# The D x term of a Mamba-2 mixer moves from VectorE to an f32 product on TensorE, under a new written order

## The chip, the cores and the metric

The kernel runs on the 8 cores of one Trainium2 chip. Cores 0 to 3 are one die, cores 4 to 7 the other. The cores don't talk to each other. The metric is the device time of one launch in microseconds (us), which the slowest core sets.

Engines: TensorE (PE; its weight loads are listed as PEld), VectorE (DVE), ScalarE (ACT), GpSimd (POOL), SyncE (SP, which issues the DMAs). Each runs its own instructions in order and waits on semaphores.

## The reference, cut to what matters

```python
x = x + 0.5 * ffn(layernorm(x), w1, w2, w3)          # ternary weights: clip(round(w / mean|w|), -1, 1)
x = x + mixer(layernorm(x))                          # below
x = x + 0.5 * ffn(layernorm(x), w1, w2, w3)
# mixer, 64 heads of 8 channels (512 in all), state of 128
z, xBC, dt = split(x @ W_in * mup)
xBC = silu(conv_b + causal convolution of 4 taps)    # gives x, B and C
dt = softplus(dt + dt_bias); dA = exp(-dt * exp(A_log))
state = state * dA + (dt * x) B^T;  y = state C      # a scan over 2048 tokens
y = y + D * x                                        # D: one number to a head
g = y * silu(z)
out = (g * rsqrt(mean(g*g) + eps) * norm_w) @ W_out
```

The input is 2 batches of 2048 tokens of 256 channels, f32.

## The kernel before

**Tiling.** Each batch is cut into 4 units of 512 tokens, a unit to a core. A core has no message from the cores ahead of it, so it works all units up to its own again: for units 0 to 2 (the light ones) it does the first ffn and as much of the mixer as gives the state at the end of the unit, and for unit 3, its own, everything. A unit has 4 tiles of 128 tokens. Units that a core lacks are zeros, so all cores do the same work.

**Stages.** An opening quantizes the ffn weights (`wsum`, `thr`, `quant`) and starts unit 0; `keep` steps are spare products on TensorE. Then the ffn of units 0 to 3 (`T` transposes, `up`, `sig`, `hid`, `hhi`, `hlo`, `down`, `res`) runs woven with the mixer's front (`t`, `dt`, `c` for the projection of a block of 128 channels, `conv` for its taps on VectorE, `csig` and `silu`, and `X`, `B`, `ds`, `state` of the light units). `decays` are 20 products on TensorE, each followed by an `Exp` on ScalarE (line 983). Then the tile stage works the 4 tiles of the own unit, and the second ffn (units 4 and 5 of the table are the halves of the own unit) ends the kernel.

**The tile stage.** For tile t: `xt` turns x to tokens on partitions (line 1007), `xdt` is dt x, `bg` (1019 to 1024) makes B on tokens and the products of B and C, `yst` (1040), `yoff` (1050) and `diag` (1077) are the three products of y, `tds` (1064) that of the state, `s` (1203) adds it to the state. POOL makes `xu`, `xw`, `sd` and `sum`; VectorE makes `t1` (1176), `t2` (1185), the big mask product `m` (1167) and `y` (1198). `turn` (1088) transposes y back to channels on partitions into the PSUM bank `YT`, `gate` adds `xD`, which is D x (1212, into `yd`), and multiplies with silu(z) (1221, into `g`), ScalarE squares g (`sqr`, 1139), and `out` (1099 and 1103) multiplies with W_out and sums the squares. `ms`, `rs`, `fin` norm the result and add it to x. ScalarE makes `btok` (1111), the 16 small copies `xb` (1121) and, once for all four tiles, `skip`: xD = D x, four copies of 128x512 (1132).

**What sets the order.** The table `ORDER` lists, for each engine, every step in the order in which the engine does it; there is no other scheduler. ScalarE's functions lie in tables: a step with `Sigmoid` after one with `Exp`, or the other way round, is preceded by a table load, which the compiler puts in. PSUM banks go round by a rule that follows the table (`places`). D is constant over a partition: channel c of block q has the factor `dcol[c, q]`.

Of the kernel before, what the change touches and what calls it, by code (L numbers as in the profile page):

```python
# [72 lines left out]
def parsed(text):  # L73
# [1454 lines left out]
```

## Time and profile before

| | us |
|---|---|
| median of 3 runs (255.34 to 258.67) | 257.86 |
| the profiled execution, its own time | 259.78 |
| its span, on its slowest core, 2 | 258.1 |
| spans of the eight cores | 245.8 to 258.1 |
| TensorE busy, of the span | 210.7 (82%) |
| VectorE busy | 188.4 (73%) |
| ScalarE busy | 176.4 (68%) |
| GpSimd busy | 157.1 (61%) |

All rows below are of core 2 in this one execution, unless a row names another core. The 1.7 us between the span and the execution's own time lie outside the engines' work. A timeline row reads: start, length, engine, line, operation, out<-in with shapes, count, and in brackets the idle time of the engine just ahead of it with what ended it. "issue" means that the trace shows nothing that the engine waited for. An f32 product is listed as two matmuls, an f32 transpose as one. Line numbers of the rows are those of the kernel before; the changed kernel's are 12 to 21 higher for the same code.

### The profile page before, as it was taken

What the parts mean: (1) busy time and instruction counts of PE and PEld (TensorE: products, weight loads), DVE (VectorE), ACT (ScalarE), POOL (GpSimd) and SP (SyncE); (2) the same over time, 40 slices, a digit from 0 to 9 for tenths busy, and PEclk for the clock granted to TensorE, in tenths of its full rate; (3) what the DMA queues carried; (4) which work ended last, traced back from release to release, by engine and by line L of the source; (5) the groups of instructions that cost most, each with busy time, mean ns of one, the idle gap of its engine ahead of it and who ended that gap; (6) DMA issues with size and microseconds to landing.
All of it is one profiled execution on the core that took longest, in us unless ns stands there. A gap on an engine that the chain in (4) does not pass through costs nothing.

```text
span 258.1 us, 6135 instructions; the slowest of 8 cores (245.8 to 258.1 us)
## 1 busy us (share of the span) xinstructions
PE 210.7 (82%) x1889; PEld 130.7 (51%) x1889; DVE 188.4 (73%) x440; ACT 176.4 (68%) x339; POOL 157.1 (61%) x172
## 2 busy tenths in 40 slices
PE   0467899899999878687779596879997986989693
PEld 0343466365555555364374243555544656678471
DVE  0399646945899956899889999489679687675423
ACT  0466899999947736873787368899799482634541
POOL 4026687899898968863670427056996893042542
PEclk9999999999999968997999888899998996899998
DMA  5995400000000000000000000000000000000002
GB/s 128 261 351 160 75 5 0 0 3 0 3 3 0 0 3 1 1 4 0 0 4 0 0 1 0 4 0 3 1 3 3 4 0 5 3 3 3 0 0 85
DMA packets 9312, 7.20 MB, mean 28 GB/s; under 512 B 4736, under 2 KB 8512, under 8 KB 9280
## 3 DMA queue, kind: packets, MB, share of 16 engines
q1 hardware_dynamic: 9280, 6.81, 9.7%
q8 instruction: 16, 0.26, 0.4%
q14 instruction: 16, 0.13, 0.2%
HBM read 6.28 MB, written 0.52 MB: 26 GB/s over the span
## 4 chain that ended last, share of the span: by engine, by line
PE 49%; issue 16%; DVE 16%; ACT 11%; DMA 4%; POOL 3%; DVEq 1%; ACTq 0%; SPq 0%; POOLq 0%
PE bank L492 14%; PE bank L514 7%; PE bank L638 6%; DMA x<-x_in 4%; PE bank L684 3%; PE bank L1099 3%; PE bank L1077 2%; DVE xc_light L897 2%; DVE dt_s L829 2%; PE bank L620 2%; DVE statsF L422 2%; PE bank L972 2%; PE bank L1040 2%; ACT shared L983 2%; ACT xn_mixer L459 1%
## 5 line engine op out<-in xcount | busy, mean ns | idle before, releaser
L492 PE MATMUL bank<-shared,w12T 128*128 128x512 f16 x176 | 44.2, 399 | 3.0 <-DVE shared L577 1.6
L638 PE MATMUL bank<-xnT,wi 128*128 128x512 f16 x150 | 36.6, 389 | 2.6 <-DVE seam L870 2.2
L897 DVE SCALAR_TENSOR_TENSOR xc_light<-bank,cw,xc_light 128x509 f32<-128x509 f32 (+2 forms) x45 | 33.4, 742 | 0.1
L592 POOL TENSOR_TENSOR shared<-shared 128x512 f16<-128x512 f32 (+1 forms) x24 | 29.8, 1245 | 3.2 <-ACT shared L586 3.0
L810 POOL TENSOR_TENSOR xc_light<-xc_light,g 128x512 f32<-128x512 f32 x15 | 19.0, 1270 | 18.4 <-ACT g L804 18.4
L492 PEld LDWEIGHTS bank<-shared,w12T 128*128 128x128 f16 x176 | 17.3, 102 | 23.5 <-issue 8.3
L577 DVE SCALAR_TENSOR_TENSOR shared<-bank,shared 128x512 f32<-128x512 f32 (+1 forms) x24 | 16.4, 684 | 13.9 <-ACT shared L568 8.5
L514 PE MATMUL bank<-w3T,shared 128*128 128x256 f16 (+1 forms) x192 | 24.6, 278 | 0.0
L638 PEld LDWEIGHTS bank<-xnT,wi 128*128 128x128 f16 x150 | 14.4, 100 | 19.3 <-issue 5.9
L514 PEld LDWEIGHTS bank<-w3T,shared 128*128 128x128 f16 (+1 forms) x192 | 18.7, 99 | 6.2 <-issue 1.0
L1121 ACT ACTIVATE XB<-xdt 32x128 f32<-32x128 f32 x64 | 19.6, 307 | 1.7 <-PE bank L1077 1.0
L446 POOL TENSOR_TENSOR rstdF<-vepsF,mhalf 128x4 f32<-128x4 f32 x6 | 6.6, 1098 | 19.2 <-DVE vepsF L438 19.2
L829 DVE SCALAR_TENSOR_TENSOR dt_s<-dt_s,dt_e 128x256 f32<-128x256 f32 x36 | 17.3, 514 | 0.9 <-issue 0.4
L568 ACT ACTIVATE shared<-bank 128x512 f32<-128x512 f32 (+1 forms) x24 | 14.2, 590 | 4.7 <-PE bank L492 4.5
L719 ACT ACTIVATE xc_light<-bank,cb,cw 128x509 f32<-128x509 f32 x15 | 11.6, 772 | 8.2 <-PE bank L638 7.9
L586 ACT ACTIVATE shared<-shared 128x512 f16<-128x512 f32 (+1 forms) x24 | 15.0, 624 | 1.7 <-DVE shared L577 1.6
L592 POOL TENSOR_TENSOR xc_light<-xc_light 128x256 f16<-128x256 f32 (+1 forms) x12 | 8.0, 668 | 11.6 <-ACT xc_light L586 11.6
L422 DVE BATCH_NORM_STATS2 statsF<-x 128x6 f32<-128x256 f32 x20 | 7.1, 414 | 10.8 <-DMA x<-x_in 10.7
L684 PE MATMUL bank<-M,lB 128*128 128x512 f32 x24 | 12.6, 676 | 2.7 <-DVE M L932 2.7
L1247 POOL TENSOR_TENSOR xu<-xdt,dec 128x512 f32<-128x512 f32 x12 | 14.7, 1249 | 0.0
L459 ACT ACTIVATE xn_ffn<-x,shiftF,rstdF 128x256 f32<-128x256 f32 x20 | 10.4, 588 | 4.3 <-POOL shiftF L448 4.3
L897 DVE SCALAR_TENSOR_TENSOR xc<-bank,cw,xc 128x509 f32<-128x509 f32 (+2 forms) x18 | 12.9, 742 | 0.4
(191 smaller groups left out, 514.0 us busy)
## 6 DMA issues: line engine op xcount, KB each, us to landing
x<-x_in SPq DMA_DIRECT2D x4, 512.0 KB, 11.9
xc<-W_in_in SPq DMA_DIRECT2D x1, 1344.0 KB, 14.1
M<-w1T_in SPq DMA_DIRECT2D x1, 704.0 KB, 6.2
dec<-w2T_in SPq DMA_DIRECT2D x1, 704.0 KB, 10.4
xu<-w3T_in SPq DMA_DIRECT2D x1, 640.0 KB, 11.4
wo<-W_out_in SPq DMA_DIRECT2D x1, 512.0 KB, 6.4
out<-x SPq DMA_DIRECT2D x2, 256.0 KB, 2.2
xu<-w3T_in SPq DMA_DIRECT2D x1, 64.0 KB, 11.2
```

Of the source, the lines that this page charges most:

```text
L492: ins = nc.tensor.matmul(dst[0:n, :], w12T[:, k, col:col + n], xsplit[f][j][:, k, 0:pass_tokens(f)], start=(k == 0 and j == 0), stop=(k == ...
L514: ins = nc.tensor.matmul(dst, hsplit[f // SPLIT][j][0:n, m, at:at + P], w3T[0:n, m, :], start=(m == 0 and j == 0 and t % 2 == 0), stop=(m ...
L577: nc.vector.scalar_tensor_tensor(out=dst, in0=src, scalar=HS, in1=factor, op0=ALU.mult, op1=ALU.mult).then_inc(hid_ready, 1)
L586: nc.scalar.activation(high, src, ACT.Copy).then_inc(hhi_ready, 1)
L592: nc.gpsimd.tensor_tensor(low, src, high, ALU.subtract).then_inc(hlo_ready, 1)
L638: ins = nc.tensor.matmul(dst[:], wi16[jw][:, k, col:col + P], xnT[:, jx, k, :], start=(i == 0), stop=(i == len(PRODUCTS) - 1))
L684: ins = nc.tensor.matmul(dst[:], lB[:, t, :], lxw[t], start=(t == 0), stop=(t == TILES - 1))
L810: nc.gpsimd.tensor_tensor(dst, dst, csig[at % 2], ALU.mult).then_inc(silu_l, 1)
L829: ins = eng.scalar_tensor_tensor(out=s[:], in0=s[:], scalar=float(LOG1P[last - 5 - i]), in1=e[:], op0=ALU.add, op1=ALU.mult)
L897: ins = nc.vector.scalar_tensor_tensor(out=dst[:, shift:], in0=src[:, 0:UNIT - shift], scalar=cw[:, n, tap:tap + 1], in1=dst[:, shift:], o ...
L1121: ins = nc.scalar.activation(XB[q * BLK:(q + 1) * BLK, c, :, q * HP:(q + 1) * HP], xdt[t % 2][c * BLK:(c + 1) * BLK, q * P:(q + 1) * P].re ...
L1247: ins = nc.gpsimd.tensor_tensor(by_head(xu[:, i, :]), src, heads_bc(dec[:, U_1 + i, t, :]), ALU.mult)
```

## The change

`xD`, `skip` and `yd` go. A matrix `Dmat` holds, for each block q of 128 channels, `dcol[:, q]` on the diagonal; ScalarE makes it once from the identity (`dmat`, four copies of 128x128). For each tile a new step `skipx` on TensorE multiplies `Dmat` with the tile's x in f32 and opens the bank `YT` with it, and `turn` is now an ordinary f32 product of y with the identity that adds to what stands there. `gate` is one multiplication from the bank. `skipx` of tiles 1 to 3 waits for the gate of the tile ahead (`g_r`), where `turn` waited for the addition into `yd`. The whole table `ORDER` is written anew, on all engines; apart from `skipx`, `skip` and `dmat` it lists the same steps.

```diff
 ORDER = {
     "tensor": parsed("""
-        wsum.0 keep.0 wsum.1 keep.1 T.0.0 T.0.1 wsum.2 keep.2 up.0.0 T.1.0 T.1.1 up.0.1 up.0.2 up.0.3 wnorm.0.0
...
+        wsum.0 wsum.1 T.0.0 T.0.1 keep.0 keep.1 keep.2 wsum.2 up.0.0 up.0.1 T.1.0 T.1.1 up.0.2 wnorm.0.0 up.0.3
...
     "vector": parsed("""
-        stats.F.0 thr.0 aggr.F.0 var.F.0 quant.0 thr.1 quant.1 stats.F.1 aggr.F.1 var.F.1 xlo.0.1 xlo.0.0 thr.2
+        stats.F.0 thr.0 aggr.F.0 var.F.0 quant.0 thr.1 stats.F.1 aggr.F.1 var.F.1 xlo.0.0 quant.1 xlo.0.1 thr.2
...
-        xD = blk_mask[:].rearrange("p i n -> p (i n)").bitcast(F32).rearrange("p (q n) -> p q n", q=Q)
+        Dmat = sb("Dmat", [P, Q, P])
...
-        yd = sb("yd", [P, Q, P])
...
+        def pe_tile_skip(pe, t):
+
+            if t > 0:
+                pe.wait_ge(g_r, t)
+            else:
+                pe.wait_ge(dmat_r, 1)
+                pe.wait_ge(silu_l, conv_at(OWN, Q))
+                pe.wait_ge(seg_read, SEGS)
+            for q in range(Q):
+                nc.tensor.matmul(YT[:, q * P:(q + 1) * P], Dmat[:, q, :], xc[:, q, t * P:(t + 1) * P],
+                                 start=(q == 0), stop=False, skip_group_check=True)
+
         def pe_tile_turn(pe, t):
             pe.wait_ge(y_r, t + 1)
-            if t > 0:
-                pe.wait_ge(yd_r, t)
-            else:
-                pe.wait_ge(seg_read, SEGS)
             for q in range(Q):
-                ins = nc.tensor.transpose(YT[:, q * P:(q + 1) * P], yi[t][:, q * P:(q + 1) * P], identf[:])
+                ins = nc.tensor.matmul(YT[:, q * P:(q + 1) * P], yi[t][:, q * P:(q + 1) * P], identf[:],
+                                       start=False, stop=True, skip_group_check=True)
             ins.then_inc(yT_r, 1)
...
-        def act_skip(act):
-
-            act.wait_ge(seg_full, SEGS)
-            act.wait_ge(silu_l, conv_at(OWN, Q))
+        def act_dmat(act):
+            act.wait_ge(pl, 16 * NPARAM)
+            act.wait_ge(cst, FFN_CONST)
             for q in range(Q):
-                ins = nc.scalar.activation(xD[:, q, :], xc[:, q, :], ACT.Copy, scale=dcol[:, q:q + 1])
-            ins.then_inc(skip_r, 1)
+                ins = nc.scalar.activation(Dmat[:, q, :], identf[:], ACT.Copy, scale=dcol[:, q:q + 1])
+            ins.then_inc(dmat_r, 1)
...
             dve.wait_ge(yT_r, t + 1)
             if t == 0:
-                dve.wait_ge(skip_r, 1)
-            else:
-                dve.wait_ge(g_r, t)
-            nc.vector.tensor_tensor(yd[:], YT[:].rearrange("p (q n) -> p q n", q=Q), xD[:, :, tok],
-                                    ALU.add).then_inc(yd_r, 1)
-            if t == 0:
                 for n in (Q - 2, Q - 1):
                     front_read_wait(dve, ("z", OWN, n))
             else:
                 dve.wait_ge(out_r, t)
                 dve.wait_ge(g2_r, t)
-            dve.wait_ge(yd_r, t + 1)
-            nc.vector.tensor_tensor(g[:], yd[:], zs[:, :, tok], ALU.mult).then_inc(g_r, 1)
+            nc.vector.tensor_tensor(g[:], YT[:].rearrange("p (q n) -> p q n", q=Q), zs[:, :, tok],
+                                    ALU.mult).then_inc(g_r, 1)
```

What the new order does at the places of which the prediction speaks. TensorE in the tile stage, from the state product of tile 1 (1064 `tds`, 1040 `yst`, 1050 `yoff`, 1088 `turn`, 1007 `xt`, 1019 to 1024 `bg`, 1077 `diag`), before:

```order
L1064 MATMUL bank<-xw,Btok 128x512
L1040 MATMUL bank<-S,xc 32x512 x4
L1050 MATMUL bank<-xu,Goff 32x512 x4
L1088 MATMUL bank<-identf,x 128x128 x4
L1007 MATMUL bank<-identf,xc 128x128 x4
L1019 MATMUL bank<-identf,xc 128x128
L1020 MATMUL bank<-xc 128x128
L1024 MATMUL bank<-xc 32x32 x16
L1040 MATMUL bank<-S,xc 32x512 x4
L1077 MATMUL bank<-XB,M 32x4x8 x64
L1050 MATMUL bank<-xu,Goff 32x512 x4
L1064 MATMUL bank<-xw,Btok 128x512
```

Here the state product is the first of the three, and one group of four transposes makes the turn. The same place now (1076 `tds`, 1052 `yst`, 1062 `yoff`, 1102 `skipx`, 1108 `turn`, 1019 `xt`, 1031 to 1036 `bg`, 1089 `diag`):

```order
L1052 MATMUL bank<-S,xc 32x512 x4
L1062 MATMUL bank<-xu,Goff 32x512 x4
L1076 MATMUL bank<-xw,Btok 128x512
L1102 MATMUL bank<-xc,Dmat 128x128 x4
L1108 MATMUL bank<-identf,x 128x128 x4
L1031 MATMUL bank<-identf,xc 128x128
L1032 MATMUL bank<-xc 128x128
L1036 MATMUL bank<-xc 32x32 x16
L1019 MATMUL bank<-identf,xc 128x128 x4
L1089 MATMUL bank<-XB,M 32x4x8 x64
L1052 MATMUL bank<-S,xc 32x512 x4
L1062 MATMUL bank<-xu,Goff 32x512 x4
```

`tds` now stands behind `yst` and `yoff`, and the four products of `skipx` (line 1102) stand ahead of each turn (line 1108).

VectorE in tiles 1 and 2, from the gate of tile 0 to that of tile 1 (1212 and 1221 are `gate`, 1198 is `y`, 1203 `s`, 1167 `m`, 1176 and 1185 `t1` and `t2`), before:

```order
L1212 TENSOR_TENSOR yd<-bank,blk_mask 128x512
L1221 TENSOR_TENSOR g<-yd,zs 128x512
L1198 TENSOR_TENSOR x<-t,bank 128x512
L1203 TENSOR_TENSOR S<-S,bank 128x512
L1167 TENSOR_TENSOR M<-shared,Gd 128x2048
L1176 TENSOR_TENSOR t<-bank,dec 128x512
L1185 TENSOR_TENSOR t<-bank,dec 128x512
L1231 TENSOR_SCALAR ms<-bank 128x1
L1212 TENSOR_TENSOR yd<-bank,blk_mask 128x512
L1221 TENSOR_TENSOR g<-yd,zs 128x512
```

Here `s` and `m` stand ahead of `t1` and `t2` of tile 2. The same place now (1234 is `gate`, 1218 `y`, 1223 `s`, 1187 `m`, 1196 and 1205 `t1` and `t2`):

```order
L1234 TENSOR_TENSOR g<-bank,zs 128x512
L1218 TENSOR_TENSOR x<-t,bank 128x512
L1196 TENSOR_TENSOR t<-bank,dec 128x512
L1223 TENSOR_TENSOR S<-S,bank 128x512
L1205 TENSOR_TENSOR t<-bank,dec 128x512
L1187 TENSOR_TENSOR M<-shared,Gd 128x2048
L1245 TENSOR_SCALAR ms<-bank 128x1
L1234 TENSOR_TENSOR g<-bank,zs 128x512
```

The additions into `yd` are gone, and `t1` and `t2` now stand ahead of `m`.

ScalarE between the first decays and the own unit's convolution (983 `decays`, 804 `csig`, 719 `c`, 730 `seg`), before:

```order
L804 ACTIVATE g<-xc_light 128x512
L719 ACTIVATE xc<-bank,cb,cw 128x509 x2
L804 ACTIVATE g<-xc_light 128x512 x2
L983 ACTIVATE shared<-bank 128x512 x6
L719 ACTIVATE xc<-bank,cb,cw 128x509
L983 ACTIVATE shared<-bank 128x512 x2
L730 ACTIVATE ldec<-bank 128x320
L983 ACTIVATE shared<-bank 128x512 x2
L804 ACTIVATE g<-xc_light 128x512
L719 ACTIVATE xc<-bank,cb,cw 128x509
L804 ACTIVATE g<-xc_light 128x512
L983 ACTIVATE shared<-bank 128x512 x2
```

Here the decays are cut into runs by `csig`, and the third `c` of the own unit stands behind ten of them. The same place now, five decays of a first unbroken run of ten and what follows them (995 `decays`, 816 `csig`, 731 `c`, 742 `seg`):

```order
L995 ACTIVATE shared<-bank 128x512 x5
L816 ACTIVATE g<-xc_light 128x512 x2
L731 ACTIVATE xc<-bank,cb,cw 128x509 x2
L816 ACTIVATE g<-xc_light 128x512
L731 ACTIVATE xc<-bank,cb,cw 128x509
L816 ACTIVATE g<-xc_light 128x512 x2
L995 ACTIVATE shared<-bank 128x512
L731 ACTIVATE xc<-bank,cb,cw 128x509
L995 ACTIVATE shared<-bank 128x512 x2
L742 ACTIVATE ldec<-bank 128x320
L731 ACTIVATE xc<-bank,cb,cw 128x509
L995 ACTIVATE shared<-bank 128x512 x4
```

The first ten decays now stand ahead of the first `csig` of unit 2 in one run, the third `c` of the own unit stands ahead of the decays that follow, and the row changes between `Exp` and `Sigmoid` less often: over the whole program 13 times, where it was 17.

## Rows read from the trace of the kernel before

**Rows 1.** The spans of all cores, with the mean granted TensorE clock.

```profile
core 2: 258.1 us, clock 0.942
...
core 4: 245.8 us, clock 0.981
```

**Rows 2.** The page, core 2: the chain that ended last, by engine.

```profile
PE 49%; issue 16%; DVE 16%; ACT 11%; DMA 4%; POOL 3%; DVEq 1%; ACTq 0%; SPq 0%; POOLq 0%
```

**Rows 3.** Busy by stretch: PE, PEld, DVE, ACT, POOL, granted clock, DMA share, GB/s.

```profile
210.00:225.00 15.00, 12.43 (x215) 9.74 (x219) 11.24 (x15) 8.68 (x28) 5.72 (x5) 0.77 0.01 2
```

**Rows 4.** Timeline of VectorE, 164 to 175 us: where it waited.

```profile
165.29 0.22 DVE L891 SCALAR_TENSOR_TENSOR xc<-bank,cw,seam 128x3 f32<-128x3 f32 x1 [2.53 <-ACT xc L719]
...
166.87 0.48 DVE L923 SCALAR_TENSOR_TENSOR wtok<-dts,live,ldec 128x256 f32<-128x256 f32 x1 [0.70 <-ACT ldec L730]
...
174.07 0.22 DVE L891 SCALAR_TENSOR_TENSOR xc<-bank,cw,seam 128x3 f32<-128x3 f32 x1 [0.36 <-ACT xc L719]
```

**Rows 5.** Timeline of ScalarE over the same stretch.

```profile
158.06 1.28 ACT L983 ACT_TABLE_LOAD   x1
159.35 1.09 ACT L983 ACTIVATE shared<-bank 128x512 f32<-128x512 f32 x2
...
164.42 0.77 ACT L719 ACTIVATE xc<-bank,cb,cw 128x509 f32<-128x509 f32 x1
```

**Rows 6.** Waits of ScalarE, 120 to 150 us: total, times, longest.

```profile
ACT as L991 <- DVE a L848: 3.1, 1, 3.1
```

**Rows 7.** Timeline of TensorE, tile 0: an f32 product and what follows it.

```profile
186.13 0.39 PE L1020 MATMUL bank<-xc 128*128 128x128 f32 x2
186.45 0.46 PE L1024 MATMUL bank<-xc 128*32 128x32 f32 x32
```

**Rows 8.** Timeline of TensorE, tiles 1 to 3.

```profile
197.37 1.85 PE L1064 MATMUL bank<-xw,Btok 128*128 128x512 f32 x2 [1.08 <-POOL xw L1255]
...
201.88 0.66 PE L1088 MATMUL bank<-identf,x 128*128 128x128 f32 x4
202.38 0.60 PE L1007 MATMUL bank<-identf,xc 128*128 128x128 f32 x4
...
209.89 1.97 PE L1099 MATMUL bank<-wo,g 128*128 128x256 f32 x8 [0.79 <-DVE S L1203]
211.69 0.95 PE L1103 MATMUL bank<-ones,g 128*128 128x1 f32 x8
213.74 0.30 PE L1019 MATMUL bank<-identf,xc 128*128 128x128 f32 x1 [1.10 <-DVE t L1185]
...
217.12 1.14 PE L1077 MATMUL bank<-XB,M 128*32 128x32 f32 x59 [1.24 <-issue]
218.19 3.59 PE L1099 MATMUL bank<-wo,g 128*128 128x256 f32 x8
...
223.79 0.63 PE L1088 MATMUL bank<-identf,x 128*128 128x128 f32 x4 [0.23 <-DVE x L1198]
...
231.33 0.63 PE L1088 MATMUL bank<-identf,x 128*128 128x128 f32 x4 [0.73 <-DVE x L1198]
```

**Rows 9.** Groups by line and form, 180 to 234 us: busy, mean ns, idle before.

```profile
L1212 DVE TENSOR_TENSOR yd<-bank,blk_mask 128x512 f32<-128x512 f32 x4 | 2.7, 685 | 0.0
...
L1132 ACT ACTIVATE blk_mask<-xc,dcol 128x512 f32<-128x512 f32 x4 | 2.6, 712 | 0.0
```

**Rows 10.** Timeline of VectorE: the gate of tile 1.

```profile
214.36 1.82 DVE L1221 TENSOR_TENSOR g<-yd,zs 128x512 f32<-128x512 f32 x1
```

**Rows 11.** Timeline of TensorE, the opening.

```profile
10.65 2.72 PE L523 MATMUL bank<-identf 128*128 128x256 f16 x12
...
18.30 1.94 PE L620 MATMUL bank<-identf,xn_ffn 128*128 128x128 f32 x8 [1.60 <-ACT xn_ffn L459]
22.73 3.57 PE L492 MATMUL bank<-shared,w12T 128*128 128x512 f16 x8 [1.40 <-DVE shared L553]
...
29.92 3.61 PE L492 MATMUL bank<-shared,w12T 128*128 128x512 f16 x16 [0.66 <-DVE shared L577]
```

More of the change, by code:

```diff
@@ new lines @@
+        X.0.1 X.0.2 X.0.3 c.1.0 down.3.1 up.3.5 c.1.1 down.3.2 c.1.2 down.3.3 down.3.4 down.3.5 t.2.0 c.1.3
+        B.0.0 t.2.1 c.1.4 ds.0.0 t.3.0 t.3.1 dt.2.0 dt.3.0 seg.1.0 X.1.0 X.1.1 X.1.2 X.1.3 B.1.0 c.2.0 c.2.1
+        c.2.2 c.2.3 c.2.4 c.3.0 decays.0 decays.1 decays.2 decays.3 decays.4 decays.5 ct.2.0 decays.6 decays.7
+        decays.8 decays.9 decays.10 c.3.1 decays.11 c.3.2 ds.1.0 c.3.3 seg.2.0 decays.12 c.3.4 decays.13
+        decays.14 decays.15 decays.16 X.2.0 decays.17 X.2.1 decays.18 B.2.0 c.3.5 X.2.2 z.3.0 z.3.1 X.2.3 z.3.2
@@ new lines @@
+        xt.0 ds.2.0 bg.0 decays.19 yst.0 xt.1 yoff.0 tds.0 z.3.3 bg.1 xt.2 diag.0 yst.1 yoff.1 tds.1 skipx.0
+        turn.0 bg.2 xt.3 diag.1 yst.2 yoff.2 tds.2 skipx.1 turn.1 out.0 bg.3 diag.2 skipx.2 out.1 yst.3 yoff.3
+        turn.2 diag.3 out.2 T.4.0 T.4.1 skipx.3 turn.3 up.4.0 up.4.1 out.3 up.4.2 down.4.0 up.4.3 up.4.4 up.4.5
+        down.4.1 down.4.2 T.5.0 T.5.1 down.4.3 down.4.4 up.5.0 up.5.1 down.4.5 up.5.2 up.5.3 up.5.4 up.5.5
+        down.5.0 down.5.1 down.5.2 down.5.3 down.5.4 down.5.5
@@ new lines @@
+        c.0.3 hhi.2.5 sig.3.0 c.0.4 apply.M.1 sig.3.1 csig.0.3 hhi.3.0 sig.3.2 hhi.3.1 t.1.0 sig.3.3 t.1.1
+        seg.0.0 dt.1.0 hhi.3.2 hhi.3.3 dts.1.2 dts.1.3 dts.1.4 c.1.0 sig.3.4 csig.0.4 c.1.1 sig.3.5 csig.1.0
+        hhi.3.4 c.1.2 hhi.3.5 apply.M.2 csig.1.1 c.1.3 B.0.0 c.1.4 t.2.0 t.2.1 apply.M.3 csig.1.2 t.3.0 t.3.1
+        csig.1.3 dt.2.0 dt.3.0 csig.1.4 seg.1.0 dts.3.2 dts.3.3 dts.3.4 dts.2.2 dts.2.3 dts.2.4 c.2.0 B.1.0
+        c.2.1 c.2.2 dmat stack.0 decays.0 decays.1 decays.2 c.2.3 decays.3 decays.4 c.2.4 decays.5 decays.6
@@ new lines @@
+        decays.7 decays.8 decays.9 csig.2.0 csig.2.1 c.3.0 c.3.1 csig.2.2 c.3.2 csig.2.3 csig.2.4 decays.10
+        c.3.3 decays.11 decays.12 seg.2.0 c.3.4 decays.13 decays.14 decays.15 decays.16 csig.3.0 csig.3.1 c.3.5
+        csig.3.2 B.2.0 csig.3.3 csig.3.4 csig.3.5 z.3.0 z.3.1 z.3.2 decays.17 decays.18 decays.19 btok.0 xb.0
+        btok.1 z.3.3 xb.1 btok.2 sqr.0 xb.2 btok.3 sqr.1 xb.3 sqr.2 apply.F.4 xhi.4.0 xhi.4.1 sig.4.0 sig.4.1
+        sqr.3 hhi.4.0 sig.4.2 hhi.4.1 hhi.4.2 sig.4.3 sig.4.4 hhi.4.3 hhi.4.4 sig.4.5 apply.F.5 hhi.4.5 xhi.5.0
@@ L126 @@
+        xhi.5.1 sig.5.0 sig.5.1 hhi.5.0 hhi.5.1 sig.5.2 sig.5.3 hhi.5.2 hhi.5.3 sig.5.4 sig.5.5 hhi.5.4 hhi.5.5
     """),
     "gpsimd": parsed("""
[L128 to L131 removed]
@@ L1399, in _ @@
                      "bg": pe_tile_bg, "yst": pe_tile_yst, "yoff": pe_tile_yoff, "tds": pe_tile_ds,
-                     "diag": pe_tile_diag, "turn": pe_tile_turn, "out": pe_tile_out}
+                     "diag": pe_tile_diag, "skipx": pe_tile_skip, "turn": pe_tile_turn, "out": pe_tile_out}
             for kind, *at in ORDER["tensor"]:
```

103 lines of the change are left out of this document (47 added, 56 removed).

## The prediction

> **What bounds the kernel now.** I first read the spans of all cores: the slowest, core 2, takes 12.3 us longer than the fastest with the same instructions, at a mean granted clock of 0.942 against 0.981 [rows 1]. So what TensorE loses to its lower level is as large as most edits here, and the slowest core need not be the same one next time. The sum is made on core 2. In the chain that ended last TensorE holds 49% of the span, VectorE 16%, ScalarE 11% [rows 2]. The stages differ, though. Through the tile stage the chain runs down TensorE, and what counts there is TensorE's own work and its few idle gaps. Ahead of that stage, between 155 and 175 us, VectorE's convolutions hold the end, and what it waits for is ScalarE [rows 4]: 2.53 us for the third `c` of the own unit, 0.70 us for `seg`, 0.36 us for a later `c`. I read next why ScalarE was late: ten decays and a table load of 1.28 us stand ahead of that `c`, which starts at 164.42 [rows 5].
>
> **The change, part by part.** The profiled execution took 259.78 us, its span 258.1, so 1.7 us lie outside and stay. That execution is 1.9 us above the median of 257.86; I carry the difference from the one to the other.
>
> *Taken off VectorE and ScalarE.* Four additions into `yd` at 0.685 us make 2.7 us of VectorE's work, and the four copies of `skip` 2.6 us of ScalarE's [rows 9]. Neither engine is the bound of the tile stage, so by themselves I count them at nothing; what they free shows in TensorE's waits, which I count below. The cover is TensorE's row of work; where that were gone, at most these 2.7 us would be on the path.
>
> *`dmat`.* Four copies of 128x128, at most 0.71 us each, the time of the same operation on 512 columns [rows 9], 2.8 us in all, and they stand ahead of `stack.0`, where ScalarE idles 3.1 us for VectorE's `dt` chain [rows 6]. Zero; if that wait were gone, up to 2.8 us of ScalarE's work, of which the next `c` would have to wait.
>
> *TensorE's new work.* The trace has no four 128x128 f32 products in a row, so I bound them. One such product alone takes from 186.13 to 186.45, 0.32 us [rows 7], so four take at most 1.28 us. Eight f32 rows with one column, which are weight loads and nothing else, take 0.95 us, and eight with 256 columns take 209.89 to 211.69, 1.80 us, at the higher level [rows 8]; with half the columns the latter gives 0.90, less than the loads. I take 0.95 for a group of four: these rows are the nearest in kind, back to back and of the same weight shape; the other end, 1.28, stays in the range. A group of four transposes took 201.88 to 202.38, 0.50 us [rows 8]. So each turn grows by 0.45 and each `skipx` adds 0.95: 1.40 a tile, 5.6 us in all.
>
> The Trainium skill, in TensorE: Matmul & The Clock Gate, section Terms, says of trn2's transpose mode that it is four times faster for f32. By that a product would cost four transposes, 2.0 us to a group, and the sum would be 4 x (1.5 + 2.0) = 14.0 us in place of 5.6. The rows above speak against it at the higher level, 0.32 us for one product where four transposes took 0.50.
>
> *TensorE's waits in the tile stage.* The new order touches five of them [rows 8]. The state product of tile 1 waits 1.08 us for POOL's `xw`; now `yst` and `yoff` stand ahead of it, two groups of about 1 us each. `out` of tile 0 waits 0.79 us for `s` of tile 2; now `skipx` of tile 1 stands between. `bg` of tile 3 waits 1.10 us for `t2`, which stood behind the mask product on VectorE; now it stands ahead. The turn of tile 2 waits 0.23 us for `y`; now `yoff` stands ahead. The turn of tile 3 waits 0.73 us; now `y` stands ahead of `ms` on VectorE and `skipx` ahead of the turn. Together 3.93 us, which I take as filled. The gap of 1.24 us in `diag` of tile 2 ends with "issue" and has no releaser, so I leave it. The stage: +5.6 - 3.9 = +1.7 us, between -1.2 (that gap gone, and `out` of tile 1 at 1.97 in place of 3.59, 1.6 less [rows 8], in a stretch with a clock of 0.77 [rows 3]) and +4.3 (1.28 for each of the eight groups).
>
> *The added wait.* `skipx` of tile t waits for the gate of the tile ahead, where the turn waited for `yd`; queued behind it are the turn and `out`, for which VectorE's next gate and ScalarE's square wait. The gate of tile 1 ended at 216.18 [rows 10], and `diag` of tile 2, which now stands ahead of `skipx`, at 218.26 [rows 8]: zero. Were that cover gone, the price is the gate's 1.82 us.
>
> *The decays.* Four table loads go. Two of them, 2 x 1.28 us, lie in the first half of the mixer's front beside VectorE's work, and I count them at nothing. The other two stand between the decays and `csig`. The third `c` of the own unit now stands ahead of the decays that follow, behind a first run of ten that ScalarE can do while it used to idle, so VectorE's wait of 2.53 us goes. What is late next is `csig` of the last light block, which has to wait for VectorE's own convolution, so the 0.70 and 0.36 us may stay. I take -2.5, between 0 (the wait moves to that `csig`) and -3.6 (all three go).
>
> The Trainium skill, in ScalarE: Activation LUTs, section What ACT_TABLE_LOAD costs, adds a drain of about 1.38 us to each load, 2.66 us for a switch; the four would then give 10.6 us of ScalarE's time. Here the next activation starts 1.29 us after the load does [rows 5], so the trace has no such drain.
>
> *The opening.* All 25 `keep` products now stand behind unit 0's transposes and right ahead of `up.0.0`. At the rate of the first twelve, 2.72 us [rows 11], they take 5.7 us, if TensorE stays at 1.2 GHz; begun at 20.0 they would put `up.0.0` at about 26.0, where it was 22.73: +3.3. If they bring the higher level, `up.0.0` takes half of 3.61 in place of 3.57 us [rows 11]: -1.8. VectorE's statistics of unit 1 go ahead of a quantization, about 2 us of work moved past `up.0.0`'s last operand. With transposes and `keep` back to back from 18.30, I expect the level to rise on the way, and take -0.5.
>
> The sum: -0.5 - 2.5 + 1.7 = -1.3 us, 258.5 for the profiled execution, and **256.6 us** for the median.
>
> **The rivals.**
> *The gains all come:* the three waits on ScalarE (1.1 more), the opening at the higher level (1.3 more), and the tile stage at -1.2 (2.9 less): 256.6 - 5.3 = 251.3. For it: core 2 lost time to the lower level in just this stage [rows 3]. Against: it takes three independent things.
> *Nothing comes in the middle:* VectorE's convolutions go on as before and wait for other things, 0 in place of -2.5: 259.1. For it: VectorE's total work there is the same. Against: its 3.6 us of idle time have one cause.
> *Slower, the f32 products at twice their price:* the tile stage decides. If TensorE falls to the lower level in it, as it did at 218.19 (3.59 us for the 1.97 of another tile [rows 8]), each of the eight groups takes 0.95 x 3.59 / 1.97 = 1.7 to 1.8 us: 8 x 0.85 = 6.8 more, 263.4. From 0.95 + 3.9 / 8 = 1.1 us a group on, new work less the filled waits is above what the decays give. The rule on the transpose mode ends at the same place. For it: the stretch at 0.77; against: there is less idle time now.
>
> **How the numbers follow.** The forecast gets 0.42, the gains that all come 0.25, nothing in the middle 0.18, the dear products 0.15. The range takes the bounds of the opening and of the tile stage to both sides and reaches over most of the first rival and most of the last: 249.5 to 262.5, which leaves out about 2 in 10. A difference of 2%, 5.2 us, is about what a measurement of this kernel can tell. Below 252.7 lies most of the first rival and a little of the forecast, 0.25; above 263.0 half of the last and the opening at +3.3 together with the second, 0.12; between them 0.63.
>
> **What would show it.** In the changed trace: a group of `skipx` or of the turn at 0.95 us from its start to the next row; no idle time ahead of `tds` of tile 1, `out` of tile 0, `bg` of tile 3 and the turns; 13 table loads; no wait of VectorE for the third `c` of the own unit; `up.0.0` at about half of 3.57 us and near 24 us. The prediction is wrong if the groups take 1.3 us or more, if TensorE waits for the gate at `skipx`, if the wait of 2.53 us comes back under another name, or if the slowest core loses or gains more to the granted clock than all of this.

## The result, and the profile after

The changed kernel takes **244.79 us** (median; 244.28 to 245.94), the kernel before in the same session 257.31 (255.34 to 258.67): a ratio of 0.9525, 95% interval 0.9452 to 0.9599. It is 12.5 us faster; I had forecast 256.6, and the range began at 249.5. The profiled executions took 259.78 and 244.92 us. In the profiled execution of before the cores of one die ran at a lower clock than the other's; such longer executions, one of 352.86 us in e1 among them, count in the medians below but not in the ratios, and sizes are checked against other profiles with the old table.

The first view to read is again that of all cores, after (answers to [rows 1]):

```profile
core 0: 240.2 us, clock 0.996
...
core 2: 242.0 us, clock 0.999
...
core 4: 243.4 us, clock 0.999
```

The cores lie within 3.2 us of each other, where they lay 12.3 apart, and between unit 0's transposes and the last `down` TensorE's clock falls on none of them in this execution. The stretch of [rows 3], after, on core 4, the slowest now:

```profile
210.00:225.00 15.00, 14.09 (x188) 12.53 (x180) 7.27 (x21) 5.44 (x14) 5.36 (x8) 1.00 0.01 2
```

The chain that ended last, after (answers to [rows 2]): VectorE's share went from 16% to 12%, ScalarE's from 11% to 8%, GpSimd's from 3% to 9%.

```profile
PE 52%; issue 13%; DVE 12%; POOL 9%; ACT 8%; DMA 4%; DVEq 0%; ACTq 0%; SPq 0%; POOLq 0%
```

To see where the time went I cut each core's timeline of TensorE at the same five instructions. They are shown for core 4 after: unit 0's first transposes, the state product of unit 0, `xt.0`, `up.4.0` and the last `down`. Inputs land at other times on every core, so the count begins at the transposes.

```profile
18.67 1.94 PE L632 MATMUL bank<-identf,xn_ffn 128*128 128x128 f32 x8 [3.52 <-ACT xn_ffn L471]
...
114.55 3.67 PE L696 MATMUL bank<-M,lB 128*128 128x512 f32 x8
...
169.79 0.60 PE L1019 MATMUL bank<-identf,xc 128*128 128x128 f32 x4
...
217.14 1.91 PE L504 MATMUL bank<-xnT,w12T 128*128 128x256 f16 x16
...
238.68 1.22 PE L526 MATMUL bank<-w3T,xc_light 128*128 128x256 f16 x8 [0.47 <-POOL xc_light L604]
```

| us, lowest to highest of 8 cores | front | middle | tile stage | last ffn |
|---|---|---|---|---|
| before | 97.4 to 105.2 | 55.8 to 58.5 | 47.1 to 50.2 | 22.8 to 24.2 |
| after | 95.1 to 96.1 | 55.2 to 55.3 | 46.7 to 47.6 | 22.7 to 22.8 |
| old table, undisturbed cores | 96.6 | 55.6 | 47.5 | 22.9 |

The third line is, stage by stage, the median of those cores with the old table on which neither of two disturbances happened (front and middle from e1, the edit alone, below; the other two from before). It sums to 222.6 us; the medians after (95.6, 55.2, 47.3, 22.7) sum to 220.8. So **the new kernel's own work is 1.8 us shorter, where my sum had 1.3, and the rest of the gain is that next to nothing disturbs it.** The 1.8 is not exact: no core with the old table had all four stages undisturbed, and the middle of 55.6 us is that of cores whose front was late; e6 below, with the new front and the old middle, takes 56.3 without a fall, by which it would be 2.5. Before, from the transposes to the end, the median core took 229.2 us and core 2, the slowest, 236.5: 6.6 and 13.9 us lost to the disturbances. Of core 2's loss 8.6 us lie in the front, 2.9 in the middle and 2.5 in the tile stage. The disturbances are these.

**Falls of the clock behind a wait.** TensorE, before, core 4: the third `c` of unit 1 and the state product of unit 1.

```profile
102.33 1.89 PE L638 MATMUL bank<-xnT,wi 128*128 128x512 f16 x6 [1.99 <-DVE seam L870]
104.01 5.91 PE L514 MATMUL bank<-w3T,shared 128*128 128x256 f16 x40
...
136.60 5.37 PE L684 MATMUL bank<-M,lB 128*128 128x512 f32 x8 [2.61 <-DVE M L932]
```

Behind the second wait the granted clock of the same core falls (two-us stretches, columns as in [rows 3]):

```profile
134.00:136.00 2.00, 0.00 (x0) 0.00 (x0) 2.00 (x6) 0.77 (x1) 0.00 (x0) 1.00 0.00 0
136.00:138.00 2.00, 1.40 (x3) 0.77 (x4) 2.00 (x8) 0.00 (x1) 1.40 (x2) 0.84 0.00 0
138.00:140.00 2.00, 2.00 (x3) 0.73 (x3) 2.00 (x5) 1.93 (x7) 1.74 (x3) 0.50 0.00 0
```

After, core 4, the same `c` and the longest wait of TensorE between 90 and 238 us; the state product, moved behind decays, takes 3.67 us:

```profile
104.62 1.46 PE L650 MATMUL bank<-xnT,wi 128*128 128x512 f16 x6 [1.31 <-DVE seam L882]
...
136.65 2.75 PE L650 MATMUL bank<-xnT,wi 128*128 128x512 f16 x12 [1.89 <-DVE M L944]
...
151.56 3.67 PE L696 MATMUL bank<-M,lB 128*128 128x512 f32 x8 [0.77 <-DVE seam L882]
```

In before and e1 the middle takes 55.6 to 55.9 us on cores without a fall, 56.6 to 57.8 with one, and 57.8 and 58.5 on the two cores with two. The last ffn takes 22.8 to 22.9 us without and 23.9 to 24.2 with one, though the wait ahead of it is 2.0 us on all eight cores of before. The tile stage of before takes 47.1 to 47.6 us, and 48.5 to 50.2 on cores 2, 3 and 7, which have a fall twice as long. So one fall goes with some 1 to 2.7 us beyond the wait itself.

**VectorE against GpSimd.** VectorE, before, core 0, then core 4: two `dt_s` operations (`dts.1.6`, `dts.1.7`), whose operands all lie in SBUF.

```profile
103.25 3.93 DVE L829 SCALAR_TENSOR_TENSOR dt_s<-dt_s,dt_e 128x256 f32<-128x256 f32 x2
...
102.86 0.96 DVE L829 SCALAR_TENSOR_TENSOR dt_s<-dt_s,dt_e 128x256 f32<-128x256 f32 x2
```

GpSimd's two `hlo` on the same cores, in the same order:

```profile
103.23 2.45 POOL L592 TENSOR_TENSOR shared<-shared 128x512 f16<-128x512 f32 x2
...
103.84 2.26 POOL L592 TENSOR_TENSOR shared<-shared 128x512 f16<-128x512 f32 x2
```

On core 0 GpSimd began 0.02 us ahead and VectorE's pair took 3.93 us; on core 4 the pair was over before GpSimd began and took 0.96. Five other cores look like core 0, and on core 2 the pair took 2.94. The Trainium skill, in SBUF — State Buffer, section SBUF: two separate sides, calls the ports that a VectorE operation with two SBUF inputs shares with GpSimd an exclusive lock, held for the whole instruction by whichever starts first; the two cores agree with that. The convolutions behind the pair come 3 us later, and TensorE waits for them.

On core 2, the slowest, an operation further ahead lost nearly as much. `dt_e` reads one tensor in SBUF and writes it back; it began within the first of three GpSimd operations that stood back to back, and ended 0.15 us behind the third. Core 2, then core 4, then TensorE's transposes behind it on core 2:

```profile
85.56 3.06 DVE L842 TENSOR_SCALAR dt_e<-dt_e 128x256 f32<-128x256 f32 x1
...
84.21 0.69 DVE L842 TENSOR_SCALAR dt_e<-dt_e 128x256 f32<-128x256 f32 x1
...
91.68 1.03 PE L620 MATMUL bank<-identf,xn_mixer 128*128 128x128 f32 x4 [2.14 <-DVE seam L870]
```

A fall of 6.8 us follows that wait. In six of the eight profiles with the old front `dt_e` takes 3.06 us or 3.07 on one to three cores, and in five of the six the slowest core is one of these; in the changed kernel it takes under 0.3 us on every core. That GpSimd held it up is read from the times alone: no run moved it.

### The profile page after: what moved, and what is told of

It is laid out like the page before. It is cut to its first block, busy times and chain, and to the rows that moved or that the text cites. A ratio compares the mean times of both kernels' runs of the same rounds, so it can differ in the third digit from the quotient of the medians.

```text
span 243.4 us, 6217 instructions; the slowest of 8 cores (240.2 to 243.4 us)
## 1 busy us (share of the span) xinstructions
PE 201.8 (83%) x1937; PEld 130.4 (54%) x1937; DVE 182.3 (75%) x436; ACT 170.2 (70%) x335; POOL 153.9 (63%) x172
## 4 chain that ended last, share of the span: by engine, by line
PE 52%; issue 13%; DVE 12%; POOL 9%; ACT 8%; DMA 4%; DVEq 0%; ACTq 0%; SPq 0%; POOLq 0%
PE bank L504 12%; PE bank L650 6%; PE bank L526 6%; DMA x<-x_in 4%; PE bank L1089 3%; PE bank L696 3%; PE bank L1120 3%; PE bank L632 2%; DVE xc_light L909 2%; ACT xn_ffn L471 2%; POOL shared L604 2%; PE bank L535 2%; PE bank L1108 2%; POOL blk_mask L1338 2%; PE bank L1052 2%
## 5 line engine op out<-in xcount | busy, mean ns | idle before, releaser
L504 PE MATMUL bank<-shared,w12T 128*128 128x512 f16 x176 | 41.1, 379 | 0.4 <-DVE shared L589 0.3
L650 PE MATMUL bank<-xnT,wi 128*128 128x512 f16 x150 | 35.6, 379 | 4.7 <-DVE M L944 3.3
L604 POOL TENSOR_TENSOR shared<-shared 128x512 f16<-128x512 f32 (+1 forms) x24 | 27.9, 1174 | 1.7 <-ACT shared L598 1.5
L504 PEld LDWEIGHTS bank<-shared,w12T 128*128 128x128 f16 x176 | 16.8, 99 | 18.4 <-issue 1.0
L526 PEld LDWEIGHTS bank<-w3T,shared 128*128 128x128 f16 (+1 forms) x192 | 18.1, 97 | 8.5 <-issue 4.8
L841 DVE SCALAR_TENSOR_TENSOR dt_s<-dt_s,dt_e 128x256 f32<-128x256 f32 x36 | 15.8, 460 | 1.8 <-ACT dt_s L806 1.5
L434 DVE BATCH_NORM_STATS2 statsF<-x 128x6 f32<-128x256 f32 x20 | 7.1, 414 | 12.5 <-DMA x<-x_in 12.4
L598 ACT ACTIVATE shared<-shared 128x512 f16<-128x512 f32 (+1 forms) x24 | 14.6, 624 | 0.4 <-DVE shared L589 0.4
L852 POOL TENSOR_TENSOR dt_e<-dts,expA 128x256 f32<-128x256 f32 x3 | 2.2, 732 | 18.7 <-DVE dts L846 18.7
L542 PE MATMUL bank<-wsum,ones 128*128 128x1 f32 x6 | 1.4, 302 | 14.6 <-ACT zs L1430 14.6
L1261 POOL TENSOR_TENSOR xu<-xdt,dec 128x512 f32<-128x512 f32 x12 | 12.6, 1080 | 0.3 <-PE bank L1062 0.3
```

Of the source, the lines that this page charges most:

```text
L504: ins = nc.tensor.matmul(dst[0:n, :], w12T[:, k, col:col + n], xsplit[f][j][:, k, 0:pass_tokens(f)], start=(k == 0 and j == 0), stop=(k == ...
L526: ins = nc.tensor.matmul(dst, hsplit[f // SPLIT][j][0:n, m, at:at + P], w3T[0:n, m, :], start=(m == 0 and j == 0 and t % 2 == 0), stop=(m ...
L598: nc.scalar.activation(high, src, ACT.Copy).then_inc(hhi_ready, 1)
L604: nc.gpsimd.tensor_tensor(low, src, high, ALU.subtract).then_inc(hlo_ready, 1)
L650: ins = nc.tensor.matmul(dst[:], wi16[jw][:, k, col:col + P], xnT[:, jx, k, :], start=(i == 0), stop=(i == len(PRODUCTS) - 1))
L841: ins = eng.scalar_tensor_tensor(out=s[:], in0=s[:], scalar=float(LOG1P[last - 5 - i]), in1=e[:], op0=ALU.add, op1=ALU.mult)
```

## The experiments

Theory 1: the granted clock. Theory 2: the edit itself pays. Theory 3: the new table shortens the chain in the middle. Theory 4, formed on the way: the pair above. Each time is a median, each ratio is to the kernel before in the same call.

### Edit or table

**e1, the edit alone.** The old table; only these steps change:

```diff
-  turn.t                      skip
+  skipx.t turn.t              dmat (ahead of stack.0)
```

> The kernel before's table with the edit alone: dmat ahead of stack.0, skipx of each tile right ahead of its turn, everything else as before. Theory 1 (the gain of 12 us is the granted clock, which the new table keeps up because TensorE no longer waits over 2 us at a stretch between 90 and 240 us; the edit by itself is worth next to nothing): 254 to 260 us, mean clocks of 0.94 to 0.98, state products of the second light unit at 5.3 us on most cores. Theory 2 (taking D x off VectorE and ScalarE is what pays): 244 to 250 us. Theory 3 (the new table shortens VectorE's and ScalarE's chain in the middle, and the clock is a by-product): 256 to 262, by the products' 3.6 us of new work less what they fill.

259.01 us against 253.07, ratio 1.0145 (1.0042 to 1.0249). The tile stage takes 48.9 to 49.6 us where it took 47.5, the front 96.5, 96.6 and 97.1 us on three cores where the pair and GpSimd do not collide and 99.8 to 103.7 on the five where they do; the two longest have `dt_e` at 3.06 us as well. Theory 2 falls: in the old order the edit costs some 1.6 us of tile stage. My +1.7 was for the new order and counts the waits that it fills, so that the two are near each other is chance.

**e2, the table alone.** The new table without `skipx` and `dmat`, with the old `skip`, `yd` and transposes.

> The new table with the old D x: skip on ScalarE ahead of xb.1, the addition into yd, turn as transposes, no skipx, no dmat. Theory 1 (clock) and theory 3 (a shorter chain): 243 to 249 us, and by theory 1 mean clocks of 0.99 or more on all cores. Theory 2 (the edit pays): 253 to 258 us.

246.04 us, ratio 0.9710 (0.9639 to 0.9780), fronts 95.4 to 97.1 and middles 55.2 on all cores. The table brings most of it. In its tile stage TensorE waits at three places (core 4; the last two rows are ScalarE's `skip` and the copies `xb`):

```profile
188.02 0.63 PE L1103 MATMUL bank<-identf,x 128*128 128x128 f32 x4 [1.01 <-DVE x L1213]
...
192.24 2.06 PE L1092 MATMUL bank<-XB,M 128*32 128x32 f32 x128 [1.96 <-ACT XB L1136]
...
205.31 1.97 PE L1114 MATMUL bank<-wo,g 128*128 128x256 f32 x8 [1.22 <-DVE x L1251]
...
184.46 2.55 ACT L1147 ACTIVATE blk_mask<-xc,dcol 128x512 f32<-128x512 f32 x4
186.91 5.08 ACT L1136 ACTIVATE XB<-xdt 32x128 f32<-32x128 f32 x16
```

The first and the third wait stand where a `skipx` would be. The second is for ScalarE: `skip` stands right ahead of the copies that `diag` needs. In the changed kernel, without `skip`, they begin at 184.42 on the same core, and `diag` does not wait.

Five cores have a fall behind the second wait (48.2 to 48.9 us), three have none (47.7). With the edit the stage takes 46.7 to 47.6 and has no fall, so in this order the edit, 5.3 us more of products, saves about half a us, and on most cores a fall as well.

**e10, `skipx` left out** (no D x in the output), everything else as changed:

```diff
-            for q in range(Q):
-                nc.tensor.matmul(YT[...], Dmat[:, q, :], xc[...], start=(q == 0), stop=False)
```

> The changed kernel without the products of skipx, so without D x in the output; the turn opens the bank, all waits stay. If the four groups lie on the path, the tile stage shortens by 4 x 0.89 = 3.6 us, 241 to 242 us. If they stand where TensorE would wait for y, S or the mask product anyway, most comes back as waits: 243.5 to 245 us.

243.02 us, ratio 0.9550 (0.9500 to 0.9599); tile stage 44.5 to 45.0. Between my two cases: 2.4 to 2.7 of the 3.6 us come off, by the medians of the changed kernel's two profiles (47.0 in e5, the changed kernel again, and 47.3). Not all of that is the products: the gaps that end with "issue" sum to 0.4 to 1.4 us a core in the changed kernel's tile stage, and to at most 0.3 here.

### Waits and the clock

**e3 and e9, spare products in the old table's waits**, 32 in two of them and 70 in five:

```diff
-  ... c.1.2 ... ds.1.0 ...
+  ... keep.3 c.1.2 ... keep.4 ds.1.0 ...          # 16 each; e9 also ahead of t.2.0, t.3.0, T.5.0
```

> The kernel before with 16 spare products (about 1.75 us at the higher level) ahead of the third c of unit 1, where TensorE waits 2.0 to 3.0 us, and 16 ahead of the state product of unit 1, where it waits 2.5 us; nothing else changed. Theory 1 (clock): the level no longer falls at 102 to 106 and at 136 to 142 us, the state product takes 3.67 us on all cores in place of 5.3, mean clocks rise by about 0.02, and the time falls by 2 to 6 us to 251 to 255. Theory 3 (a shorter chain): the clock may rise, the time stays within 1 us of the kernel before.

> The kernel before with 70 spare products in five long waits of TensorE: 16 ahead of the third c of unit 1, 14 ahead of the first t of unit 2, 10 ahead of the first t of unit 3, 16 ahead of the state product of unit 1, 14 ahead of the transposes of the last half. Theory 1 (the granted clock): from unit 0's first transposes to the first state product 96 to 98 us on most cores, where it is now 97 to 105; the state product of unit 1 at 3.67 us and the last stretch at 22.9 us on all cores; the time falls by 2 to 5 us. The tile stage may cost 1 to 2 us more, as it did with the first 32 spares, when its gaps that end with issue fell elsewhere; that would eat up to 2 of it. Theory 3 (the order's shorter chain): falls go, the time stays where it is or rises.

256.19 us, ratio 1.0108 (1.0006 to 1.0209), and 255.53, ratio 0.9988 (0.9945 to 1.0031): the 2 to 6 and 2 to 5 us that I expected by theory 1 did not come. The mechanism shows, though: in e9 no core but one has a fall between the opening and the tile stage, and the last ffn is at 22.8 us on seven cores. But the fronts stay at 99.8 to 104.0 us on seven cores, without such falls on six of these (as on core 5 of e3, 99.8): that is what led me to the pair. The two longest, 102.4 and 104.0, have `dt_e` at 3.06 us or 3.07. And the tile stage rose to 47.9 to 50.9 (47.7 to 51.4 in e3), with waits of 1.8 us for `xw` and gaps that end with "issue" at other places. What the spares saved they gave back there.

**e4, one wait of the changed kernel made longer**, by two `down` moved behind it; **e11, the same and one more**:

```diff
-  c.1.0 down.3.1 up.3.5 c.1.1 down.3.2 c.1.2 ...     down.4.2 T.5.0 T.5.1
+  c.1.0 up.3.5 c.1.1 c.1.2 down.3.1 down.3.2 ...     T.5.0 T.5.1 down.4.2   # the right half in e11 only
```

> The changed kernel with two steps of TensorE moved: the second and third down of unit 3 stand behind the third c of unit 1 and not ahead of it, so that the wait of 1.31 us ahead of that c grows to about 3.4 us and two products of 1.04 us come after it. Theory 1 (clock): the level falls behind this wait on most cores, and the time rises by 1 to 3 us. Theory 3 (a shorter chain): at most 0.5 us more.

> The changed kernel with two of TensorE's waits made longer by three steps moved behind them: the two downs of unit 3 as before, and the third down of the first half behind the transposes of the last half, whose wait grows from 1.11 to about 2.1 us. Theory 1 (the granted clock): the level falls at the first place on about half of the cores, 1.5 us each, and at the second on some, 1.2 us each; the slowest core has both or one: 246 to 248.5 us. Theory 3: 245 to 245.7.

> The changed kernel itself, as a control on the chip of the kernels beside it: 243.5 to 246 us, no low stretch of the granted clock between 30 and 238 us on any core. From its distance to the run with two steps moved (245.98) follows what a longer wait costs: by the clock theory 1 to 2 us, by the theory of the shorter chain nothing that can be told.

e4 245.98 us (ratio 0.9703, 0.9644 to 0.9761), e11 247.01 (0.9701, 0.9654 to 0.9749), the changed kernel again, e5, 245.01 (0.9583, 0.9507 to 0.9659). In e4 two cores show the same wait with and without a fall; core 0, then core 1:

```profile
104.12 2.72 PE L653 MATMUL bank<-xnT,wi 128*128 128x512 f16 x6 [3.07 <-DVE seam L885]
...
101.85 1.46 PE L653 MATMUL bank<-xnT,wi 128*128 128x512 f16 x6 [3.08 <-DVE seam L885]
```

The stretch from the first `down` to the state product takes 82.3 to 82.6 us on the four cores of e4 and the six of e11 with a fall, and 80.9 to 81.0 on those without: 1.6 us for one fall, and none for the wait alone. The second wait of e11 grew to only 1.54 us, and nothing fell there. In e5 core 4 has a fall too (82.5 us), 2 us behind the end of a wait of 1.50 us; the other seven cores have the same wait and no fall. I had expected none. Theory 1 stands as a price per fall; theory 3 gives no reason for two groups of cores with the same wait.

**e12, 8 spares in each of the changed kernel's three longest waits:**

> The changed kernel with 8 spare products (0.9 us) in each of its three longest waits between 100 and 120 us, where one core in eight still fell in two profiles. Theory 1 (the granted clock): no fall on any core, the stretch to the first state product 81.0 us on all, 0 to 1 us less than the changed kernel, 243.5 to 245; if the spares delay the steps behind them or move the gaps of issue, up to 1 us more.

247.47 us, ratio 0.9726 (0.9667 to 0.9786): worse than the 246 us at most that I expected, and not by the front, which stays at 95.0 to 96.1 us, without a fall. The tile stage took 48.3 to 49.1 us in place of 46.7 to 47.6, and 50.3 to 50.7 on three cores with a fall. TensorE's gaps on core 0:

```profile
194.02 0.43 PE L1094 MATMUL bank<-XB,M 128*32 128x32 f32 x15 [1.34 <-issue]
...
213.11 0.77 PE L1094 MATMUL bank<-XB,M 128*32 128x32 f32 x35 [0.68 <-issue]
```

### The table in halves, and the opening

**e6, new up to the last `down` of unit 3, old from there; e7, the other way round, with the edit.**

> The new table up to the last down of unit 3 and the old table from there on, with the old D x. Theory 1 (the granted clock): the stretch from the first down to the first state product takes 81 us on all cores (before: 80.4 to 88.2); the falls at the state product of unit 1 and at the transposes of the last half stay, the middle takes 56 to 58 us; 247 to 251 us. Theory 3 (the middle's chain is what the new table shortens): 253 or more, since the middle is the old one.

> The old table up to the last down of unit 3 and the new table from there on, with the edit. Theory 1 (the granted clock): the stretch to the first state product takes 79.5 us on cores without a fall and 82 to 88 on those with one; from there all cores take the 125.2 us of the changed kernel; the cores lie several us apart again, 248 to 252 us. Theory 3 (the middle's chain): 244 to 247 us.

e6 250.22 us, ratio 0.9797 (0.9711 to 0.9884); e7 250.94, ratio 0.9848 (0.9739 to 0.9957). By these ratios the halves bring 2.0% and 1.5%, of the 4.2% that the changed kernel (e5) brings in the same call. In e6 all fronts are 95.3 to 96.6 us and what differs between cores comes later: middles 56.3, with falls 57.7 to 58.8; tile stages 47.2 to 47.8, with falls 50.0. In e7 the fronts are 95.9 to 102.1, and the tile stages 46.7 to 48.0. The new half is undisturbed where it comes first; behind the old front, two middles of e7 still have a fall (56.9), and the others take 55.2 to 56.6, not the 55.2 that I expected on all cores.

**e8, the changed kernel without the 25 spare products:**

> The changed kernel without its 25 spare products in the opening. If they bring the higher level that unit 0's first products run at, these take 3.6 us for eight in place of 1.8, the first down comes 1 to 3 us later and the time rises by as much, to 246 to 248 us. If the opening is bound by VectorE or by the DMAs, the time stays within 0.7 us of the changed kernel, or falls by up to 1 us, since the first product no longer stands behind them.

246.47 us, ratio 0.9646 (0.9569 to 0.9722), 1.5 above e5; the first `down` comes 15.6 us behind the transposes in place of 15.1 in e5 and 14.6 in the first profile of the changed kernel (medians). The spares are worth about a us, the lower end of what I expected.

### The pair alone

**e13, the old table with the pair moved; e14, e7 with the same; e15, e13 with two `down` in the wait of the third `c`:**

```diff
-  conv.1.1.0 dts.1.6 dts.1.7 conv.1.1.1 ... conv.1.2.3 res.3 dts.1.8
+  conv.1.1.0 conv.1.1.1 ... conv.1.2.3 res.3 dts.1.6 dts.1.7 dts.1.8
-  c.1.1 down.3.0 c.1.2 down.3.1 down.3.2        # e15
+  c.1.1 down.3.0 down.3.1 down.3.2 c.1.2
```

> The kernel before with two operations of VectorE moved: the pair of dt steps that took 3.93 us on seven of eight cores, where it began 0.02 us after GpSimd's two hlo, and 0.96 us on the eighth, where it was over before them, now stands behind the residual of unit 3. Theory 4 (besides the clock, VectorE and GpSimd get into each other's way there): the pair takes under 2 us on all cores, the wait of 1.82 us ahead of the next t goes, from unit 0's first transposes to the first state product 96.5 to 98.5 us on most cores, and the time falls by 2 to 4 us. Theory 1 alone (the clock): the falls behind the third c stay, and the time within 1 us of the kernel before.

> The run with the old table up to the last down of unit 3 and the new one from there on (250.94 us), with the same pair moved. Theory 4: what was left between that run and the changed kernel was mostly the pair and the falls behind it: 246 to 248.5 us, 96.5 to 98.5 us to the first state product. Theory 1 alone: 250 to 252.

> The kernel before with the pair moved and two downs of unit 3 put ahead of the third c of unit 1, so that TensorE works 2.1 us of its wait of 3.0 us there. Theories 1 and 4 together: no fall up to the first state product, 96 to 97 us to it on nearly all cores, about 1 us less than with the pair alone, 250 to 252 us; the falls at the state product of unit 1 and in the last stretch stay. If the downs are not ready there and hold up the c, 0 to 1 us more than with the pair alone.

254.67 us, ratio 0.9980 (0.9913 to 1.0047); 253.00, 0.9942 (0.9896 to 0.9989); 253.97, 0.9994 (0.9948 to 1.0039). In e13 the front did what theory 4 said, a median of 98.1 us where it was 101.4 before; the totals did not: what theory 4 gave for them, 2 to 4 us less, 246 to 248.5 and 250 to 252 us, missed three times. The middle rose to 57.2 to 59.3 us, 57.2 even without a fall. TensorE of e13, core 0, shows where: the moved steps now stand ahead of the statistics for the next transposes, which come late, and behind the new wait `seg` runs at the lower level, 0.84 us for the 0.50 of other units.

```profile
120.35 1.06 PE L635 MATMUL bank<-identf,xn_mixer 128*128 128x128 f32 x8 [2.20 <-ACT xn_mixer L474]
121.87 1.05 PE L644 MATMUL bank<-wi,xnT 128*128 128x64 f16 x24 [0.46 <-POOL xnT L785]
...
123.69 0.84 PE L678 MATMUL bank<-a,tok_mask 128*128 128x192 f16 x6
```

Nor did these runs touch `dt_e`: it takes 3.06 us on the slowest core of e13 and on three cores of e14, the slowest among them.

**What stays open.** Both disturbances are shown in place, but no small change to the old table took them out without a new one elsewhere; only its halves did. So how the gain divides between them on the slowest core isn't measured, and what moving `dt_e` alone would bring wasn't tried. Nor is it shown why one core falls at a wait and its neighbour doesn't.

## Why the prediction was wrong

*The step that failed* stands at its very start: "what TensorE loses to its lower level is as large as most edits here, and the slowest core need not be the same one next time". I read the loss on core 2 as chance that stays, and made the sum on that core with it inside. I priced every wait that the new order fills at its own length; the runs show some 1 to 2.7 us more where a fall follows. VectorE's collisions with GpSimd, 3 us for the pair and 2.5 for `dt_e`, had no term at all. The spread of 12.3 us between cores with the same instructions [rows 1] was itself a thing to explain: VectorE's rows of a slow and a fast core, side by side, would have shown the 3.93 against 0.96, and on core 2 the 3.06 against 0.69. My last sign of being wrong, that the slowest core might lose or gain more to the granted clock than all of this, names a part of what came, but no rival priced it. My rival "the gains all come" held falls only in the opening and the tile stage, and ended at 251.3.

*The opening*, -0.5: the undisturbed front went from 96.6 to 95.6 us. Up to the first `down` more came off, 14.6 us in place of 17.0 (medians), and 1.4 of it went again on the way to the state product (80.9 us in place of the 79.5 of e1's cores without a collision). On core 2 `up.0.0` began at 23.92, near 24 as said, and at the higher level: fifteen products in 3.40 us, where [rows 11] had eight in 3.57.

```profile
18.97 4.97 PE L535 MATMUL bank<-identf 128*128 128x256 f16 x25
...
23.92 3.40 PE L504 MATMUL bank<-shared,w12T 128*128 128x512 f16 x15
```

*The decays*, -2.5: the wait did go. VectorE's waits from 131 us to the first `xdt`, after, core 4, are one row (answers to [rows 4]); there are 13 table loads. `dmat` took 0.39 us a copy ahead of ScalarE's wait for `a`, which is still there (answers to [rows 6]): zero, as said.

```profile
DVE xdt L1169 <- PE bank L1019: 0.6, 1, 0.6
...
ACT as L1003 <- DVE a L860: 3.2, 1, 3.2
```

But the undisturbed middle shortened by 0.4 us, not 2.5. The wait that I priced belongs to a core with falls: one, from 160.0 to 163.4 us, stands right ahead of core 2's 2.53 us. On core 3 of before, whose middle has no fall, VectorE waited 0.4 us for the own unit's `c`, and it was busy through nearly the whole middle, as it is in the changed kernel. Two rows of core 3 before, then core 4 after (VectorE's busy time in the middle):

```profile
DVE xc L891 <- ACT xc L719: 0.4, 1, 0.4
...
117.20:173.10 55.90, 53.41 (x136) 1.00 0.01 1
...
114.55:169.79 55.24, 53.13 (x139) 1.00 0.01 1
```

So VectorE's own work holds the middle. That is my rival "nothing comes in the middle", for the reason given with it, that VectorE's total work there is the same.

*The tile stage*, +1.7: -0.2 on undisturbed cores. The price was right: `skipx` takes 0.89 us to the turn behind it and the turn 0.94, for 0.95; the five waits are filled; `skipx` waits for no gate. What I left standing, the gap that ends with "issue", shrank to 0.68 on core 4, where it had been 1.54 (answers to [rows 8]):

```profile
185.96 1.13 PE L1076 MATMUL bank<-xw,Btok 128*128 128x512 f32 x2
186.92 1.05 PE L1102 MATMUL bank<-xc,Dmat 128*128 128x128 f32 x8
187.81 1.11 PE L1108 MATMUL bank<-identf,x 128*128 128x128 f32 x8
188.75 0.27 PE L1031 MATMUL bank<-identf,xc 128*128 128x128 f32 x1
...
211.84 0.42 PE L1089 MATMUL bank<-XB,M 128*32 128x32 f32 x11 [0.68 <-issue]
212.19 1.99 PE L1120 MATMUL bank<-wo,g 128*128 128x256 f32 x8
```

TensorE's busy time in the whole stage on core 4, before and after:

```profile
172.10:219.61 47.51, 41.20 (x826) 1.00 0.01 3
...
169.79:217.14 47.35, 45.88 (x873) 1.00 0.01 3
```

It works 4.7 us more, where I had 5.6, and idles 1.5 us in place of 6.3, so that 4.8 us of idle time went where I had 3.9. The copies of `skip`, which I counted at nothing, have a price in the new order: they stand ahead of e2's wait of 1.96 us. In the rival of the dear products the figure from which they outweigh the decays does not come out as written: 0.95 + 3.9 / 8 is 1.44. Eight groups, less 2.0 us of transposes and 3.9 of waits, pass 2.5 us from 1.05 us a group on.

By the rule of the Trainium skill on the transpose mode, in TensorE: Matmul & The Clock Gate, section Terms, a group would have taken 2.0 us, an estimate from its factor of four. The trace differs, and the measurement decides: a group of products takes 0.89 to 0.94 us against 0.50 for four transposes, about twice.

*Yd and its cover*: the gate takes 0.68 or 0.69 us in every tile, where `g` had taken 1.39, 1.82 [rows 10], 0.69 and 0.69 us. One of its inputs is now in PSUM. VectorE's busy time in the tile stage fell by more than the 2.7 us of the additions, from 36.5 to 33.0 us on core 4.

```profile
200.29 0.69 DVE L1234 TENSOR_TENSOR g<-bank,zs 128x512 f32<-128x512 f32 x1
```

So the sum came out near the undisturbed difference, -1.3 for -1.8, by luck: two of its three parts are off by two us in opposite directions. The answer missed by 12 us because the disturbances were not in it.

## What to carry to other kernels

Where cores with the same instructions differ, put the same stage of a slow and a fast core side by side before costing an edit: what differs is a price that a new order can save or bring. Count a wait of TensorE with what runs behind it, and look for VectorE operations with all operands in SBUF that run beside GpSimd's: here a start some hundredths of a us earlier or later decided over 2 to 3 us. A wait that stands behind such a disturbance is no gain of its own on the other cores. Filling one such place was worth nothing here when the next one took over; compare stages over all cores, not totals.

## What the runs showed of the hardware

- The same wait of 3.07 us is followed by a fall on one core and by none on another, and the fall costs 1.6 us there.
- A start 0.02 us behind GpSimd cost a pair of VectorE operations 3 us; begun 0.06 us ahead, on core 6 of e3, the same pair took 1.72. An operation with one SBUF input, `dt_e`, took 3.06 us beside three GpSimd operations, and 0.28 in the changed kernel.
- Gaps of TensorE that end with "issue", in the stretch with 128 small matmuls a tile, moved and grew with 24 spare products some 80 us ahead of them: the longest is 1.45 us in e12, 0.96 in the changed kernel, and 0.30 in e10, which has 16 products fewer. Fewer instructions do not always shorten them: in e8, with 25 fewer in the opening, the longest is 1.28 us, in an earlier tile. What ends them isn't shown.
